# Lists of the first four expert blocks from 11 tiles, and the first block's products between the last tiles' products

## The chip, the cores and the metric

One core of one Trainium2 chip runs the whole program. The time is the device time of that core in microseconds (us), the median of three runs. Times inside the trace count from the start of the profiled span.

## What is computed

Two batches of 1024 tokens, 256 wide. Each token goes through cross attention over 77 context rows (16 heads of 16), a small mixing layer with a norm ahead of it, and a layer of eight experts of which each token takes its best two:

```python
x = x + xattn(_layernorm(x), ctx, ctx, mask, ...)
x = x + ffn(_layernorm(x), ...)
# in ffn:
h = x + layer_norm(x) @ attn_w.T
t = layer_norm(h)
logits = t @ gate_w.T
top_vals, top_idx = top_k(logits, 2);  rw = softmax(top_vals)
for e in range(8):
    oe = (silu(t @ gate_proj[e].T) * (t @ up_proj[e].T)) @ down_proj[e].T
    out = out + comb[:, e:e+1] * oe          # comb: rw at the chosen experts
return h + out
```

## The kernel before

**Tiles.** The 2048 tokens are 16 tiles of 128. One pipeline (`tiles` on every engine, driven by `pipeline`, L158) takes a tile through nine stages; the stage names of L127 are lags, in steps: LN1 0, XT 1, QK 2, PV 3, PROJ 4, LN2 5, MIX 6, LIST 7, SCATTER 8. So step 6 works on the scores of tile 4 and on the projection of tile 2. Each engine runs its own list of instructions in order and waits on semaphores. In the first steps VectorE also does work for all tiles at once: `moments_x(g)` (L1204: mean and variance of four tiles of x, L1208 and L1211) at steps 3, 4 and 5, `add_bias` (L1245) at steps 4, 5 and 6, `constants()` (L1248) and `chunk_values()` (L1219) at step 3.

**Lists.** For each tile TensorE makes the router's logits (`logits`, L1580), VectorE picks two experts (`choices`, L1114 to L1127, the last of it `chosen`), TensorE ranks the tokens inside each expert (`ranks`, L1538), GpSimd adds the tile to the running count (`chosen_so_far`, L663 to L673) and writes token and weight into `lists` in HBM with two indirect transfers (`scatter`, L675). The rows to be gathered (`z2`) and the sums to be added to (`x_sb`, `sum_of`, L659) are stored to HBM by SyncE.

**First four blocks.** An expert block is 128 list rows. There are 36 (`USUAL_BLOCKS`), in order of expert. The first `SOON` = 4 blocks belong to expert 0 and are filled from the lists as they stand after the first `SOON_TILES` = 13 tiles: SyncE waits for the scatters of those tiles (L558), loads four list blocks (L560), and GpSimd gathers their rows (`soon_places`, L749; `gather_rows`, L759). If expert 0 had fewer than 512 rows by then, `missing` (L1061) pads the gap, and this is counted into the blocks. Tiles from `SOON_TILES` on are "late" (L419): they have buffers of their own for their list entries.

**Drain.** After the pipeline each engine has a hand-written order, `drain` (GpSimd L711, ScalarE L942, VectorE L1298, TensorE L1710), in which the rest of the last tiles and the start of blocks 0 and 1 (`b0`, `b1`) stand between each other. `rows_T` (L1685, L928, L1283) transposes a block's rows and splits them into high and low parts; `gate_up(half, block, slot, (0,))` makes half of the gate product in six matmuls, `(1,)` the same half of the up product; `silu_of` (L936) and `act_of` (L1291) follow. In before the order on TensorE is:

```python
projection(t15); z_T(t14); z2_T(t13); mixing(t14); z_T(t15); logits(t13)
pe.wait_ge(place_done, SOON_TILES)
rows_T(b0); mixing(t15); z2_T(t14); ranks(t13)
gate_up(0, b0, slot, (0,)); logits(t14); gate_up(0, b0, slot, (1,))
z2_T(t15); ranks(t14); rows_T(b1); gate_up(1, b0, slot, (0,)); logits(t15)
gate_up(1, b0, slot, (1,))
```

**Blocks.** Then `experts_` runs: at step `it` TensorE makes the gate and up products of block it-1, transposes and multiplies by the down weights (L1799 to L1805) for block it-2, and transposes the rows of block `it`. The down products of block n wait for `y_done` n, that is for VectorE's `weighted` of block n-1 (L1439), which adds to `so_far`, the sums gathered by GpSimd (`gather_sums`, L767). GpSimd's `serve` (L793) loads the list of a block, gathers its rows, writes the finished block back to the output (L817) and gathers `so_far`, one after the other; block 4's list (`load_list`, L830) is loaded only when all lists are complete (L789). VectorE computes the tables of the blocks (`block_counts` L1365, `block_rows`, `row_table`, `block_tables` L1395, `due_tables` L1410) at steps 2 and 3; ScalarE and VectorE read from them which weights to split.

Of the kernel before, what the change touches and what calls it, by code (L numbers as in the profile page):

```python
# [46 lines left out]
SOON, SOON_TILES = 4, 13  # L47
# [123 lines left out]
def xattn_moe(nc, x, ctx, mask, wqT, wkT, wvT, woT, awT, gwT, columns, bv, bo, slot_rows, experts, out):  # L171
    with ExitStack() as stack:
# [199 lines left out]
        iota_done, router_const = sem("iota_done"), sem("router_const")  # L372
        listed = [sem(f"listed{i}") for i in range(2)]
# [27 lines left out]
        def ranks_of(tile):  # L401

            n = number(tile)
            if not isinstance(n, int) or n < TILES + STEPS_BEHIND - LIST:
                return ranks_ps
            return bank[7][:, EXPERTS:2 * EXPERTS] if n == TILES - 1 else ranks_ps if n >= SOON_TILES else bank[6][:, 0:EXPERTS]
# [186 lines left out]
        def _(pool):  # L593
# [81 lines left out]
            def scatter(t):  # L675
                wait_apart(pool, pair_done, number(t) + 1, pool_met)
                for k in range(TOPK):
                    nc.gpsimd.indirect_dma_start(
                        lists, bass.IndirectOffsetOnAxis(ap=pos_of(t)[:, k:k + 1], axis=0),
                        pair_of(t)[:, k, :], None, bounds_check=LIST_ROWS - 1).then_inc(listed[t[1]], 16)  # L680
# [30 lines left out]
            def drain():  # L711
                t10, t11, t12, t13, t14, t15 = (tile(n) for n in range(TILES - 6, TILES))
                scatter(t10)
                chosen_so_far(t11)
                scatter(t11)
                chosen_so_far(t12)
                scatter(t12)
                root(1, t14, xf_done, TILES - 3)
                root(3, t13, z2_done, TILES - 4)
                root(1, t15, xf_done, TILES - 2)  # L720
                soon_places()
                gather_rows(0, 0)
                root(3, t14, z2_done, TILES - 3)
                gather_rows(1, 1)
                chosen_so_far(t13)
                root(3, t15, z2_done, TILES - 2)
                scatter(t13)
                chosen_so_far(t14)
                sum_of(t12)
                sum_of(t13)  # L730

                pool.wait_ge(z2_out[0], 16 * TILES // 2)
                pool.wait_ge(tT_ps, TILES - 1)
                gather_rows(2, 2)
                chosen_so_far(t15)
                sum_of(t14)
                sum_of(t15)
                scatter(t14)
                scatter(t15)
                pool.wait_ge(z2_out[1], 16 * TILES // 2)  # L740
                pool.wait_ge(tT_ps, TILES)
                gather_rows(3, 3)
                soon_sums()

# [43 lines left out]
            for par in range(2):  # L788
                pool.wait_ge(listed[par], 16 * TOPK * TILES // 2)  # L789
                pool.wait_ge(z2_out[par], 16 * TILES // 2)  # L790
            pool.wait_ge(acc_out, 16 * (TILES - SOON_TILES))
# [46 lines left out]
        def _(act_e):  # L838
# [103 lines left out]
            def drain():  # L942
# [10 lines left out]
                o_out(t15)  # L953
                u_out(t14)
                t_out(t13)
                u_out(t15)
                rows_T(b0)
                shares(t13)
                t_out(t14)
                silu_of(b0, 0)  # L960
                t_out(t15)
                rows_T(b1)
# [17 lines left out]
            def experts_(it, only=None):  # L980
# [19 lines left out]
                if number_is(it, SOON - 1):  # L1000
                    act_e.wait_ge(due_done, 1)
                    late, early = due_late(act_e, it, held), due_early(act_e, it, held)
# [8 lines left out]
        def _(dve):  # L1011
# [117 lines left out]
            def tiles(it):  # L1129
# [68 lines left out]
                for g in range(2, len(X_PARTS)):  # L1198
                    if number_is(it, PV + g - 2):
                        moments_x(g)  # L1200
                if number_is(it, PV):
                    constants()
# [95 lines left out]
            def drain():  # L1298
# [26 lines left out]
                second_rows(t13)  # L1325
                first_rows(t15)
# [6 lines left out]
                rows_T(b0)  # L1333
# [3 lines left out]
                listing(t13)  # L1337
                second_rows(t15)
                choices(t14)
                act_of(b0, 0)  # L1340
                places(t14)
                picks(t14)
                rows_T(b1)
# [66 lines left out]
            def due_tables():  # L1410
# [6 lines left out]
                                             expert_f[0:1, 1:EXPERTS].unsqueeze(1).to_broadcast([1, J, EXPERTS - 1]), ALU.mult))  # L1417
                with nc.allow_low_precision(reason="one of seven is not 0: a whole number under 8"):
# [8 lines left out]
            def experts_(it, only=None):  # L1427
# [17 lines left out]
                if number_is(it, 3):  # L1445
                    block_tables()
# [15 lines left out]
                if number_is(it, 2):  # L1462
                    row_table()
                if number_is(it, SOON - 1):
                    due_tables()
                    due = due_late(dve, it, held), due_early(dve, it, held)
# [8 lines left out]
        def _(pe):  # L1475
# [234 lines left out]
            def drain():  # L1710
# [16 lines left out]
                projection(t15)  # L1727
                z_T(t14)
                z2_T(t13)
                mixing(t14)  # L1730
                z_T(t15)
                logits(t13)

                pe.wait_ge(place_done, SOON_TILES)
                rows_T(b0)
                mixing(t15)
                z2_T(t14)
                ranks(t13)
# [4 lines left out]
                gate_up(0, b0, slot, (0,))  # L1743
                logits(t14)
                gate_up(0, b0, slot, (1,))
                z2_T(t15)
                ranks(t14)
                rows_T(b1)
                gate_up(1, b0, slot, (0,))
# [102 lines left out]
```

## Time and profile before

| | us |
|---|---|
| median of three runs | 558.07 (558.04 to 558.34) |
| profiled execution, its time | 553.56 |
| profiled execution, its span | 552.0 |
| TensorE busy in the span | 510.8 (93%) |
| VectorE, ScalarE, GpSimd busy | 340.7, 262.9, 262.2 |
| mean granted TensorE clock | 0.968 of full |

The tile pipeline fills the first 166 us, the drain goes to about 197 us, the blocks take the rest. A row of a timeline is: start, duration, engine, line, operation, output<-inputs, shapes, count, and in square brackets the engine's idle time before it with what ended it. A row of the chain of waits is: start, duration, and the engine or transfer that the end hung on in that time. The profiled execution was 4.5 us faster than the median of the three runs.

### The profile page before, as it was taken

Reading aid. Unit: us, or ns where it says so; the run is one execution under the profiler, and the core shown is the slowest. Engines: PE = TensorE matmul, PEld = TensorE weight load, DVE = VectorE, ACT = ScalarE, POOL = GpSimd, SP = SyncE. Lnnn points to the kernel's source line nnn. Section 1 sums busy time; section 2 is a strip of 40 time slices with the busy share of each in tenths; the row PEclk is TensorE's granted clock in tenths of the full one; section 3 lists DMA queues with packets and bytes.
Section 4 is the critical chain, followed back from the end, with each engine's and each line's share of the span. In section 5 each row is a group of like instructions: output and inputs, shape, how many; then the busy total and the mean of one; then the engine's idle time right before and its main releaser. Section 6 shows DMA issues by size and latency. Waiting matters only on the chain.

```text
span 552.0 us, 13710 instructions
## 1 busy us (share of the span) xinstructions
PE 510.8 (93%) x3389; PEld 443.2 (80%) x3390; DVE 340.7 (62%) x804; ACT 262.9 (48%) x526; POOL 262.2 (48%) x430
## 2 busy tenths in 40 slices
PE   4688999999998898899999999999999999999992
PEld 4466888888876687788888888988888888989892
DVE  3788878888886585244586475366343484567531
ACT  1536866667563452232583363255332463456320
POOL 3133344587786574464336454345444444542312
PEclk9899988999998698899999999999999999999998
DMA  7820010010100156641102664441261111540000
GB/s 250 258 120 21 20 40 19 20 38 20 39 21 11 50 110 183 205 164 33 35 29 81 209 201 139 142 152 48 87 209 38 48 38 39 155 151 23 21 18 28
DMA packets 22376, 48.47 MB, mean 88 GB/s; under 512 B 8816, under 2 KB 14066, under 8 KB 22211
## 3 DMA queue, kind: packets, MB, share of 16 engines
q1 hardware_dynamic: 13432, 34.40, 19.1%
q0 software_dynamic: 7232, 13.19, 8.2%
q10 hardware_dynamic: 1675, 0.46, 0.5%
q8 instruction: 14, 0.23, 0.2%
q14 instruction: 23, 0.19, 0.2%
HBM read 39.30 MB, written 9.78 MB: 89 GB/s over the span
## 4 chain that ended last, share of the span: by engine, by line
PE 67%; DVE 10%; issue 7%; DMA 7%; POOL 4%; ACT 3%; POOLq 1%; DVEq 0%; SPq 0%; ACTq 0%
PE psum L1670 16%; PE psum L1671 16%; PE psum L1672 16%; PE psum L1785 5%; PE psum L1522 4%; PE psum L1506 3%; DVE s_max L1138 2%; DMA lists<-pair,pos 2%; PE psum L1501 2%; PE psum L1638 2%; DMA so_far<-out_x,add_at 1%; PE psum L1607 1%; PE psum L1690 1%; ACT tT L876 1%; DVE s_sb L1144 1%
## 5 line engine op out<-in xcount | busy, mean ns | idle before, releaser
L1670 PE MATMUL psum<-split_w,tb_hi 128*128 x288 | 117.0, 406 | 0.8 <-issue 0.8
L1671 PE MATMUL psum<-split_w,tb_hi 128*128 x288 | 112.9, 392 | 0.0
L1672 PE MATMUL psum<-split_w,tb_lo 128*128 x288 | 112.6, 391 | 0.0
L940 ACT ACTIVATE silu<-psum 128x512 f32<-128x512 f32 x72 | 43.1, 598 | 120.7 <-PE psum L1672 110.3
L1453 DVE TENSOR_TENSOR aT_lo<-psum,aT_hi 128x512 fp32r<-128x512 f32 x72 | 46.4, 686 | 73.3 <-ACT aT_hi L995 72.2
L1670 PE MATMUL psum<-split_w,aT_hi 128*128 x288 | 85.4, 296 | 6.7 <-DVE aT_lo L1453 6.7
L817 POOL DMA_INDIRECT out_x<-o_sb,add_at x36 | 37.5, 1042 | 101.3 <-DVE o_sb L1439 94.3
L1671 PE MATMUL psum<-split_w,aT_hi 128*128 x288 | 82.6, 287 | 0.0
L1672 PE MATMUL psum<-split_w,aT_lo 128*128 x288 | 82.6, 287 | 0.0
L1670 PEld LDWEIGHTS psum<-split_w,tb_hi 128*128 128x128 f32 x288 | 54.5, 189 | 11.2 <-issue 1.3
L1672 PEld LDWEIGHTS psum<-split_w,tb_lo 128*128 128x128 f32 x288 | 54.2, 188 | 11.5
L1670 PEld LDWEIGHTS psum<-split_w,aT_hi 128*128 128x128 f32 x288 | 56.0, 194 | 7.9 <-issue 7.8
L1671 PEld LDWEIGHTS psum<-split_w,tb_hi 128*128 128x128 f32 x288 | 54.5, 189 | 8.7
L1296 DVE TENSOR_TENSOR act<-psum,silu 128x512 f32<-128x512 f32 x72 | 48.8, 685 | 19.5 <-issue 19.3
L995 ACT ACTIVATE aT_hi<-psum 128x512 fp32r<-128x512 f32 x72 | 39.1, 596 | 40.7 <-PE psum L1785 39.8
L1671 PEld LDWEIGHTS psum<-split_w,aT_hi 128*128 128x128 f32 x288 | 56.2, 195 | 0.1
L1672 PEld LDWEIGHTS psum<-split_w,aT_lo 128*128 128x128 f32 x288 | 56.1, 195 | 0.0
L762 POOL DMA_INDIRECT rows<-z_rows,gather_at x36 | 41.5, 1152 | 30.5 <-POOL gather_at L805 28.7
L1017 DVE TENSOR_TENSOR split_w<-split_w x42 | 48.9, 1221 | 4.6 <-ACT split_w L976 4.6
L769 POOL DMA_INDIRECT so_far<-out_x,add_at x36 | 37.1, 1030 | 30.4 <-issue 20.9
L1439 DVE SCALAR_TENSOR_TENSOR o_sb<-psum,blk,so_far 128x256 f32<-128x256 f32 x36 | 17.3, 481 | 51.1 <-PE psum L1672 25.4
L933 ACT ACTIVATE xnT<-psum,vecs 128x128 f32<-128x128 f32 x72 | 29.1, 456 | 35.0 <-PE psum L1690 35.0
(182 smaller groups left out, 949.2 us busy)
## 6 DMA issues: line engine op xcount, KB each, us to landing
split_w<-in_experts SPq DMA_DIRECT2D x28, 768.0 KB
split_w<-in_experts SPq DMA_DIRECT2D x1, 3072.0 KB
z_rows<-rows SPq DMA_DIRECT2D x16, 128.0 KB, 1.7
out_x<-x_sb SPq DMA_DIRECT2D x16, 128.0 KB, 1.7
x_sb<-in_x SPq DMA_DIRECT2D x3, 512.0 KB, 8.4
rows<-z_rows,gather_at POOLq DMA_INDIRECT x36, 3.0
so_far<-out_x,add_at POOLq DMA_INDIRECT x36
out_x<-o_sb,add_at POOLq DMA_INDIRECT x36
```

The source lines that it names most:

```text
L762: nc.gpsimd.indirect_dma_start(zg[:, place_, :], None, z2_rows, bass.IndirectOffsetOnAxis(ap=gather_at[:, place_, :], axis=0), bounds_chec ...
L769: nc.gpsimd.indirect_dma_start(so_far[:, par, :], None, out_rows, bass.IndirectOffsetOnAxis(ap=add_at[:, par, :], axis=0), bounds_check=TO ...
L817: nc.gpsimd.indirect_dma_start(out_rows, bass.IndirectOffsetOnAxis(ap=add_at[:, c.par, :], axis=0), y[:, c.par, :], None, bounds_check=TOK ...
L933: nc.scalar.activation(tbT[:, a.par, k, :], bank[6][:, k * P:(k + 1) * P], ACT.Identity, bias=vecs[:, b2_c, k:k + 1], scale=vecs[:, g2_c, ...
L940: nc.scalar.activation(silu[:, half, :], bank[2 * half], ACT.Silu).then_inc(silu_done, 1)
L995: nc.scalar.activation(aT_hi[:, 4 * half:4 * half + 4, :], bank[4 + half], ACT.Copy).then_inc(aTh_done, 1)
L1017: nc.vector.tensor_tensor(low(slot, part), low(slot, part).bitcast(F32), high(slot, part).bitcast(F32), ALU.subtract).then_inc(w_ready, 1)
L1296: nc.vector.tensor_tensor(act[:, half * 512:half * 512 + 512], bank[1 + 2 * half], silu[:, half, :], ALU.mult).then_inc(act_done, 1)
L1453: nc.vector.tensor_tensor(aT_lo[:, 4 * half:4 * half + 4, :], bank[4 + half].rearrange("p (i t) -> p i t", i=4), aT_hi[:, 4 * half:4 * hal ...
L1670: nc.tensor.matmul(dst, hi, w_hi, start=first, stop=False)
L1671: nc.tensor.matmul(dst, hi, w_lo, start=False, stop=False)
L1672: return nc.tensor.matmul(dst, lo, w_hi, start=False, stop=last)
```

## The change

`SOON_TILES` goes from 13 to 11. The scatters of the late tiles (now 11 to 15) count on a semaphore of their own, for which GpSimd waits ahead of block 4's list. In `drain` the order changes on four engines. In the first steps `moments_x` and `constants` stand one step earlier. In the blocks, `block_tables` moves from the start of step 3 to the end of step 2, the first four instructions of `due_tables` move ahead of the low part of block 1's activations in step 3 (`first_dues`), and one of two table readings of step 3 goes.

```diff
-SOON, SOON_TILES = 4, 13
+SOON, SOON_TILES = 4, 11
...
-            return bank[7][:, EXPERTS:2 * EXPERTS] if n == TILES - 1 else ranks_ps if n >= SOON_TILES else bank[6][:, 0:EXPERTS]
+            return bank[7][:, EXPERTS:2 * EXPERTS] if n == TILES - 1 else ranks_ps if n >= TILES - 3 else bank[6][:, 0:EXPERTS]
...
-                        pair_of(t)[:, k, :], None, bounds_check=LIST_ROWS - 1).then_inc(listed[t[1]], 16)
+                        pair_of(t)[:, k, :], None, bounds_check=LIST_ROWS - 1).then_inc(listed_late if late(t) else listed[t[1]], 16)
...
@@ GpSimd, drain
                 chosen_so_far(t12)
-                scatter(t12)
+                soon_places()
+                gather_rows(0, 0)
                 root(1, t14, xf_done, TILES - 3)
                 root(3, t13, z2_done, TILES - 4)
                 root(1, t15, xf_done, TILES - 2)
-                soon_places()
-                gather_rows(0, 0)
                 root(3, t14, z2_done, TILES - 3)
                 gather_rows(1, 1)
                 chosen_so_far(t13)
                 root(3, t15, z2_done, TILES - 2)
+                scatter(t12)
+                chosen_so_far(t14)
                 scatter(t13)
-                chosen_so_far(t14)
-                sum_of(t12)
-                sum_of(t13)
 
                 pool.wait_ge(z2_out[0], 16 * TILES // 2)
                 pool.wait_ge(tT_ps, TILES - 1)
                 gather_rows(2, 2)
                 chosen_so_far(t15)
-                sum_of(t14)
-                sum_of(t15)
+                for t in (t12, t13, t14, t15):
+                    sum_of(t)
                 scatter(t14)
-                scatter(t15)
                 pool.wait_ge(z2_out[1], 16 * TILES // 2)
                 pool.wait_ge(tT_ps, TILES)
                 gather_rows(3, 3)
                 soon_sums()
+                scatter(t15)
...
             for par in range(2):
-                pool.wait_ge(listed[par], 16 * TOPK * TILES // 2)
                 pool.wait_ge(z2_out[par], 16 * TILES // 2)
+            pool.wait_ge(listed_late, 16 * TOPK * (TILES - SOON_TILES))
...
@@ ScalarE, drain
                 o_out(t15)
+                rows_T(b0)
                 u_out(t14)
                 t_out(t13)
                 u_out(t15)
-                rows_T(b0)
                 shares(t13)
                 t_out(t14)
                 silu_of(b0, 0)
+                rows_T(b1)
                 t_out(t15)
-                rows_T(b1)
                 silu_of(b0, 1)
...
@@ ScalarE, step 3 of the blocks (VectorE the same)
-                    late, early = due_late(act_e, it, held), due_early(act_e, it, held)
+                    late, early = None, due_early(act_e, it, held)
...
@@ VectorE, tiles
-                    if number_is(it, PV + g - 2):
+                    if number_is(it, QK + g - 2):
                         moments_x(g)
-                if number_is(it, PV):
+                if number_is(it, QK):
                     constants()
...
@@ VectorE, drain
                 second_rows(t13)
+                rows_T(b0)
                 first_rows(t15)
                 kept_rows(t15)
                 mixed(t14)
...
                 choices(t13)
                 second_rows(t14)
-                rows_T(b0)
                 mixed(t15)
                 mixed_stats(t15)
                 norm_moments(3, t15)
                 listing(t13)
+                act_of(b0, 0)
                 second_rows(t15)
+                rows_T(b1)
                 choices(t14)
-                act_of(b0, 0)
                 places(t14)
                 picks(t14)
-                rows_T(b1)
                 choices(t15)
                 act_of(b0, 1)
...
@@ VectorE, blocks
-                if number_is(it, 3):
-                    block_tables()
+                if number_is(it, SOON - 1):
+                    first_dues()
...
                     row_table()
+                    block_tables()
...
@@ TensorE, drain
                 projection(t15)
+
+                pe.wait_ge(place_done, TILES - 3)
+                rows_T(b0)
                 z_T(t14)
                 z2_T(t13)
                 mixing(t14)
-                z_T(t15)
-                logits(t13)
-
-                pe.wait_ge(place_done, SOON_TILES)
-                rows_T(b0)
-                mixing(t15)
-                z2_T(t14)
-                ranks(t13)
 
                 pe.wait_ge(w_ready, PARTS)
                 pe.wait_ge(tbl_done, 1)
                 slot = slot_at(b0)
                 gate_up(0, b0, slot, (0,))
+                z_T(t15)
+                logits(t13)
+                mixing(t15)
+                gate_up(0, b0, slot, (1,))
+                z2_T(t14)
+                ranks(t13)
+                rows_T(b1)
                 logits(t14)
-                gate_up(0, b0, slot, (1,))
+                gate_up(1, b0, slot, (0,))
                 z2_T(t15)
                 ranks(t14)
-                rows_T(b1)
-                gate_up(1, b0, slot, (0,))
                 logits(t15)
                 gate_up(1, b0, slot, (1,))
```

## Rows read from the trace of the kernel before

**Rows 1.** Timeline of TensorE, 213 to 240 us, rows with idle time.
```profile
227.99 0.38 PE L1670 MATMUL psum<-split_w,aT_hi 128*128 x1 [1.99 <-DVE aT_lo L1453]
239.80 0.38 PE L1670 MATMUL psum<-split_w,aT_hi 128*128 x1 [0.57 <-DVE aT_lo L1453]
```
**Rows 2.** Timeline of VectorE, 199 to 250 us, the sum of block 2.
```profile
237.42 0.48 DVE L1439 SCALAR_TENSOR_TENSOR o_sb<-psum,blk,so_far 128x256 f32<-128x256 f32 x1 [7.25 <-DMA so_far<-out_x,add_at]
```
**Rows 3.** Chain that ended last, in order of time, 200 to 240 us.
```profile
202.52 5.83 DMA lists<-pair,pos
...
210.15 3.88 DMA blk<-lists
...
233.49 3.80 DMA so_far<-out_x,add_at
```
**Rows 4.** Timeline of VectorE, first 50 us.
```profile
22.16 0.80 DVE L1138 TENSOR_REDUCE s_max<-psum 128x8 f32<-128x616 f32 x1 [2.58 <-PE psum L1607]
...
26.58 1.40 DVE L1208 BATCH_NORM_STATS2 stats_x<-x_sb 128x6 f32<-128x256 f32 x4
...
29.25 0.26 DVE L1037 RECIPROCAL o_rec<-psum 128x16 f32<-128x16 f32 x1
...
48.83 1.40 DVE L1208 BATCH_NORM_STATS2 stats_x<-x_sb 128x6 f32<-128x256 f32 x4
```
**Rows 5.** Timeline of TensorE, around 51 us.
```profile
51.28 0.44 PE L1501 MATMUL psum<-ident,o_sb 128*128 128x128 f32 x2 [1.55 <-DVE o_sb L1042]
```
**Rows 6.** Chain that ended last, in order of time, 160 to 200 us.
```profile
175.36 2.59 DMA lists<-pair,pos
...
182.21 3.01 DMA rows<-z_rows,gather_at
```
**Rows 7.** Timeline of GpSimd, 160 to 210 us.
```profile
167.77 0.98 POOL L678 DMA_INDIRECT lists<-pair,pos  x1 [0.30 <-issue]
...
190.69 1.13 POOL L678 DMA_INDIRECT lists<-pair,pos  x1 [0.55 <-issue]
...
193.41 1.54 POOL L661 TENSOR_TENSOR x_sb<-x_sb,h 128x256 f32<-128x256 f32 x2
195.12 1.09 POOL L762 DMA_INDIRECT rows<-z_rows,gather_at  x1 [0.16 <-issue]
...
196.82 0.17 POOL L673 COPY pair<-tokens 128x2 int32<-128x2 int32 x1
...
207.35 1.01 POOL L769 DMA_INDIRECT so_far<-out_x,add_at  x1 [0.30 <-DMA lists<-pair,pos]
```
**Rows 8.** Timeline of TensorE, 175 to 191 us.
```profile
175.76 1.13 PE L1506 MATMUL psum<-wo,oT 128*128 128x256 f32 x4 [0.47 <-ACT oT L863]
...
180.19 2.08 PE L1506 MATMUL psum<-aw,uT 128*128 128x256 f32 x4
...
188.80 0.49 PE L1670 MATMUL psum<-split_w,tb_hi 128*128 x1 [0.61 <-issue]
...
190.29 0.51 PE L1506 MATMUL psum<-gw,tT 128*128 128x8 f32 x4
```
**Rows 9.** Timeline of ScalarE, 189 to 193 us.
```profile
189.01 1.28 ACT L940 ACT_TABLE_LOAD   x1
190.49 0.60 ACT L940 ACTIVATE silu<-psum 128x512 f32<-128x512 f32 x1 [0.19 <-PE psum L1672]
192.54 0.81 ACT L876 ACTIVATE tT<-psum,vecs 128x128 f32<-128x128 f32 x2 [1.45 <-PE psum L1501]
```
**Rows 10.** Timeline of VectorE, 192 to 193 us.
```profile
192.03 0.17 DVE L1127 TENSOR_TENSOR chosen<-hot 128x8 bf16<-128x8 f32 x1
192.40 0.69 DVE L1296 TENSOR_TENSOR act<-psum,silu 128x512 f32<-128x512 f32 x1 [0.20 <-PE psum L1672]
```
**Rows 11.** Stretches: TensorE busy (instructions), granted clock, DMA share, GB/s.
```profile
183.00:186.00 3.00, 0.99 (x5) 0.50 0.15 46
...
216.00:219.00 3.00, 3.00 (x16) 0.50 0.59 212
```

More of the change, by code:

```diff
@@ L372, in xattn_moe @@
         iota_done, router_const = sem("iota_done"), sem("router_const")
+        listed_late = sem("listed_late")
         listed = [sem(f"listed{i}") for i in range(2)]
@@ L1408, in block_tables, with first_dues @@
                 dve.sem_inc(tab_done, 1)
-            def due_tables():
+            def first_dues():
                 step(nc.vector.tensor_scalar(due[:, 0:EXPERTS - 1], ahead[:, 2:EXPERTS + 1], -2.0, None, ALU.add))
@@ L1417, in due_tables @@
                                              expert_f[0:1, 1:EXPERTS].unsqueeze(1).to_broadcast([1, J, EXPERTS - 1]), ALU.mult))
+            def due_tables():
                 with nc.allow_low_precision(reason="one of seven is not 0: a whole number under 8"):
@@ L1463, in experts_ @@
                     row_table()
+                    block_tables()
                 if number_is(it, SOON - 1):
                     due_tables()
-                    due = due_late(dve, it, held), due_early(dve, it, held)
+                    due = None, due_early(dve, it, held)
                 if is_due(it, c, has):
```

## The prediction, made before the changed kernel was run

> **What bounds the kernel now.** I read four views. The timeline of TensorE in the blocks' stage shows hardly a pause; of its idle times two last 1.99 us (the one shown and one at 214.7 us) and one ends at 239.80 us after 0.57 us [rows 1]. All end with the low part of the activations on VectorE, so the question is what VectorE waited for. Its timeline says it: ahead of 239.80 us it stood still for 7.25 us until `so_far` of block 2 had come from HBM, at 237.4 us [rows 2]. The chain of waits takes this back along GpSimd: the last scatter of the lists (issued 202.52 us, landed 5.83 us later), block 4's list at 210.15 us, block after block served, the gather of `so_far` for block 2 at 233.49 us with 3.80 us to land [rows 3]. From 240 us on TensorE works almost without a stop. So, up to 240 us, **the end hangs on GpSimd's queue**, and TensorE has some slack under it: the two stops of 1.99 us are hidden. GpSimd's own rows in the drain [rows 7] show what delays that queue.
>
> All times below are those of the trace of before; the gain at the start is subtracted at the end.
>
> **Start of the kernel: -1.55 us.** `moments_x` and `constants` each move a step earlier. The work moved into step 2 starts in before at 26.58 us and ends where the next instruction starts, at 29.25 us: 2.67 us. It goes into a wait of 2.58 us [rows 4], so it costs 0.1 us at most. In step 3 the next four tiles' moments take its place (nothing gained, as the attention product was awaited there). The last group goes from the end of step 5 to that of step 4, where another stood. What is gained is step 5's 1.40 us of statistics and the aggregations behind them [rows 4]: VectorE comes earlier to the instruction that TensorE awaits for 1.55 us [rows 5]. I take 1.55; the bounds are 0 (another wait fills it) and 1.6. SyncE's extra zero rows for two more tiles go out in its idle time, and the padding arithmetic moved to tile 11 is two tiny instructions on VectorE ahead of a product it awaits: nothing each.
>
> **Block 0's rows come earlier: about 7.5 us, which is not the gain.** From the second scatter of the last needed tile (175.36 us) to the landed rows (182.21 + 3.01 = 185.22) are 9.86 us [rows 6]. After the change tile 10 is the last needed, its second scatter is at 167.77 us [rows 7], so the rows are there at 177.6 us; the projection of tile 15 ends at 175.76 + 1.13 = 176.9 [rows 8]. SyncE holds tile 11's and 12's rows behind that wait until about 172.3 us; their next users come after 178.
>
> **The new drain, by hand.** A half run of gate or up takes 190.29 - 188.80 = 1.5 us at full clock; four row products took 1.13 us at full and 2.08 us at half clock, a factor 1.84, so 2.7 us at half [rows 8]. Mixing of tile 14 ends at 182.1, as before. The first gate run stands next, at half clock as in this stretch of before: 184.8. Behind it z_T(t15), 0.44 [rows 5], 185.2; ScalarE 0.81 [rows 9] and 0.2 to hand over, 186.2; mixing(t15) 1.13, 187.3; up run 1.5, 188.8; z2_T(t14), 189.2; t_out(t14) on ScalarE, 190.2. Only now may ScalarE load the silu table and run silu: 189.01 to 191.09 in before, 2.1 us [rows 9], so 192.3. VectorE has `act_of(b0, 0)` **ahead of** `second_rows(t15)` and of `choices(t14)`, and these wait for silu: act 0.69 [rows 10] and 0.2, 193.2; then rows of tile 15 and the two splits of block 1, 256 columns each, some 0.4 each (estimate from the 0.69 for 512 columns), 194.3; the choice of tile 14 took from the logits' end at 190.80 [rows 8] to 192.20 [rows 10], some 1.3: **195.6 instead of 192.2**. TensorE's `ranks(t14)` waits for it and the half block behind it too.
>
> On GpSimd `chosen_so_far(t14)` waits for that choice, and `scatter(t13)`, a gather and `chosen_so_far(t15)` are queued behind it. Scatter, count and copy took from 190.14 (the idle 0.55 ahead of 190.69) to 193.41, 3.3 us; the gather ends 1.26 us after the sums' end at 194.95; count and copy 0.35 [rows 7]: 198.9, 200.2, **200.5 us instead of 196.99** (196.82 + 0.17). Next GpSimd makes four sums instead of two (+1.54) and two scatter instructions less (2 x 1.28, with their idle 0.30 [rows 7]) before it has gathered the first two `so_far`: 208.36 + 3.5 + 1.5 - 2.6 = 210.8. Only then comes `scatter(t15)`, and block 4's list waits for its landing. Second instruction at 210.8 + 0.3 + 1.28 = 212.4.
>
> **Its landing** I bound by 2.59 us (a quiet queue, [rows 6]) and 5.83 us (with weights loading, [rows 3]); the list load in the same stretch took 3.88. I take 4.9, the middle of the two loaded ones: 217.3. The list is asked for 1.8 us after that (208.35 to 210.15 [rows 3]): 219.1 instead of 210.15, **+8.9**. If TensorE regains its clock one run earlier, 1.2 us less for the gate run and a little for the mixing: +7.5. In before it stayed at 0.50 over a stretch busy for only 0.99 of 3 us [rows 11], which the change fills; so I take the middle, +8.2. From block 4's list to `so_far` of block 2 GpSimd's sequence is the same, so 239.80 moves by this too.
>
> *The Trainium skill (DMA: Bandwidth & Descriptors, "Anatomy of one DMA — SWDGE") gives such a small transfer from GpSimd a fixed cost of about 2.0 us; by it the sum would be 2.9 us smaller. The 5.83 us [rows 3] speak against it. The same skill (ScalarE: Activation LUTs, "What ACT_TABLE_LOAD costs") counts 2.66 us for a table switch with its drain, which would add 1.4 us to the silu step; the 1.28 us and no drain [rows 9] speak against it.*
>
> **What else moves.** TensorE's two stops of 1.99 us vanish or shrink, since the tables leave VectorE's path and one table reading goes; both lie before 239.80 us, in slack, and bring nothing while GpSimd is late. The longer stop ahead of that point (about 8 to 10 us) brings the half clock: after the stop of 1.99 us, 3.0 us ran at 0.50, which lost 1.5 us [rows 11]. After 239.80 nothing hides this: +1.5 (0 to 3).
>
> **Sum:** 8.2 - 1.55 + 1.5 = +8.15 us. The profiled execution took 553.56 (span 552.0) and would take 561.7; the median lies 4.5 above it, and I put the difference on the median: 558.07 + 8.15 = 566.2.
>
> **Rivals.**
> - *Small delay.* Landing in 2.6 us (-2.3), clock back early throughout (-2.4 from +8.9, so +4.2), no half clock after the stop: 4.2 - 1.55 = +2.7, 560.7 us. For it: scatters land in 2.59 us on a quiet queue. Against: weights load from about 205 us.
> - *Faster: GpSimd is not late.* Place: the landing of `scatter(t15)`. If it comes by 208.35 us as before, because the choices come as early as the rows of block 0 suggest, only the tables' path counts: the start's 1.55 us and the slack of 0.57 give 556; if block 4's list came earlier still, TensorE would gain both stops and their slow clock, down to 551. It decides at a list delay of 1.6 us. For it: block 0's rows are 7.5 us earlier. Against: GpSimd's order, by which this scatter is last.
> - *No change:* list delay of about 1.5 us, same start: 558.
> - *Not what it says:* with 11 tiles expert 0 could lack rows and padding make a 37th block. Counting the reference's choices for its inputs gives 904 rows of expert 0 in 11 tiles (512 needed) and 36 blocks either way, so this is nearly excluded; it would cost a block, over 9 us: 575.
>
> **Chances:** forecast 0.63, small delay 0.17, faster 0.13, no change 0.05, padding 0.02. Slower by over 0.2% (about what a measurement of this kernel can tell from no change): 0.82; within: 0.05; faster: 0.13. The forecast's own span is 563 to 570.5 (landing 2.6 to 5.8, clock 0 to 3, start 0 to 1.6); with the small delay the range begins at 559.5.
>
> **What would show it.** Right: block 4's list load moves from 210 to 216 us or later; GpSimd's count of tile 15 after 199; VectorE's choice of tile 14 after 194, right behind `act_of`; a TensorE stop of over 5 us before block 3's down products, ended by `so_far`, and a granted clock of 0.50 behind it; 1.5 us less at step 6. Wrong: a list load by 211 us, or no such stop, or a VectorE that isn't held by silu.

## The result and the profile after

The changed kernel took **565.23 us** (median); the ratio to the kernel before, run beside it on the same chip, is **1.0119** (95% interval 1.0069 to 1.0169). Run again later, unaltered, it had a median of 563.25 us and a ratio of 1.0077 (1.0028 to 1.0127). So it is slower by 4 to 7 us. The forecast was 566.2. One of its first four executions took 591.64 us, at a granted clock of 0.832, and is not in the ratio.

The profiled execution took 563.67 us against 553.56: 10.1 us more. That is more than the ratio says, and the first reading is of why. The granted clock over 20 to 36 us stood at 0.50; the columns are stretch, length, TensorE busy (instructions), then weight loads, VectorE, ScalarE, GpSimd, granted clock, DMA share and GB/s:

```profile
20.00:36.00 16.00, 15.15 (x85) 12.19 (x83) 11.11 (x33) 5.61 (x13) 1.62 (x2) 0.50 0.76 267
...
245.00:248.00 3.00, 0.00 (x0) 0.00 (x0) 1.33 (x3) 0.00 (x0) 1.88 (x3) 0.50 0.16 45
248.00:251.00 3.00, 2.90 (x13) 2.90 (x14) 2.27 (x5) 0.00 (x0) 2.04 (x4) 0.50 0.27 88
```

In before the same 16 us had 0.96. But kernels without the start edit have that stretch slow too (0.79 in the one that undoes it, 0.50 in the kernel before with new tables) and one with it has 0.95 (the start edit alone). It falls differently from execution to execution and is not counted for or against the change. To be free of it, I count times in the drain **from the issue of tile 10's second scatter**: 167.77 us in before, 170.11 in after.

What the change did stands in GpSimd's timeline:

```profile
170.11 0.98 POOL L679 DMA_INDIRECT lists<-pair,pos  x1 [0.31 <-issue]
...
192.76 1.13 POOL L679 DMA_INDIRECT lists<-pair,pos  x1 [0.31 <-issue]
194.19 0.98 POOL L679 DMA_INDIRECT lists<-pair,pos  x1 [0.31 <-issue]
197.13 0.19 POOL L670 TENSOR_TENSOR before<-before,chosen 128x8 bf16<-128x8 bf16 x1 [1.95 <-DVE chosen L1126]
...
200.53 1.10 POOL L761 DMA_INDIRECT rows<-z_rows,gather_at  x1 [0.31 <-issue]
201.66 0.21 POOL L670 TENSOR_TENSOR before<-before,chosen 128x8 bf16<-128x8 bf16 x1
...
201.95 1.41 POOL L662 TENSOR_TENSOR x_sb<-x_sb,h 128x256 f32<-128x256 f32 x2
203.32 1.43 POOL L662 TENSOR_TENSOR x_sb<-x_sb,h_late 128x256 f32<-128x256 f32 x2
...
211.32 1.13 POOL L768 DMA_INDIRECT so_far<-out_x,add_at  x1 [0.30 <-issue]
...
214.12 1.00 POOL L679 DMA_INDIRECT lists<-pair,pos  x1 [0.31 <-issue]
220.81 0.60 POOL L746 DMA_DIRECT2D blk<-lists  x1 [5.69 <-issue]
```

The count of tile 14 (197.13) waits 1.95 us for VectorE's choice; the count of tile 15 starts at 201.66; four sums follow, the two gathers of `so_far`, and only at 214.12 the second instruction of tile 15's scatter. GpSimd then stands still for 5.69 us, most of it until that scatter has landed, and block 4's list is loaded at 220.81. Counted from tile 10's scatter that is 50.7 us, where before had 42.4 [rows 3, 7]: **8.3 us later**. The chain of waits takes it on from there:

```profile
214.12 1.00 POOL lists L679
215.13 4.00 issue
219.17 0.05 issue
...
220.81 2.03 DMA blk<-lists
...
231.04 5.22 DMA out_x<-o_sb,add_at
...
242.03 3.56 DMA so_far<-out_x,add_at
```

It has no name for the landing here; I read it as the time from the issue at 214.12 to 219.17, 5.05 us. Block 4's list lands in 2.03 us, the write of block 0 in 5.22 (5.53 in before, from 222.22 us), and the sums of block 2 in 3.56.

Why the choice was late, VectorE shows:

```profile
194.09 0.69 DVE L1295 TENSOR_TENSOR act<-psum,silu 128x512 f32<-128x512 f32 x1 [2.04 <-ACT silu L939]
194.70 0.59 DVE L1028 TENSOR_SCALAR rows<-h_late,mv,rstd 128x256 f32<-128x256 f32 x1
195.22 0.28 DVE L1286 CAST tb_hi<-xnT 128x256 fp32r<-128x256 f32 x1
195.53 0.42 DVE L1288 TENSOR_TENSOR tb_lo<-xnT,tb_hi 128x256 fp32r<-128x256 f32 x1
...
196.87 0.17 DVE L1126 TENSOR_TENSOR chosen<-hot 128x8 bf16<-128x8 f32 x1
```

`act_of(b0, 0)` waits 2.04 us for silu, and the choice of tile 14 comes right behind it and its followers. Silu itself waited for tile 14's transposed rows and the table load, on ScalarE:

```profile
191.34 0.81 ACT L875 ACTIVATE tT<-psum,vecs 128x128 f32<-128x128 f32 x2 [2.04 <-PE psum L1503]
192.17 1.28 ACT L939 ACT_TABLE_LOAD   x1
193.46 0.60 ACT L939 ACTIVATE silu<-psum 128x512 f32<-128x512 f32 x1
```

At the other end of the chain stands TensorE, whose timeline has one long stop, ahead of block 3's down products:

```profile
181.75 0.41 PE L1692 MATMUL psum<-ident,rows 128*128 128x128 f32 x2 [2.67 <-DMA rows<-z_rows,gather_at]
...
183.76 2.07 PE L1508 MATMUL psum<-aw,uT 128*128 128x256 f32 x4 [0.23 <-ACT uT L868]
...
186.37 0.40 PE L1674 MATMUL psum<-split_w,tb_lo 128*128 x1
186.60 0.40 PE L1672 MATMUL psum<-split_w,tb_hi 128*128 x1
...
229.82 0.38 PE L1672 MATMUL psum<-split_w,aT_hi 128*128 x1 [1.26 <-issue]
248.10 0.58 PE L1672 MATMUL psum<-split_w,aT_hi 128*128 x1 [8.52 <-DVE aT_lo L1454]
```

In the place of 0.57 us [rows 1] stand 8.52, ended by VectorE's activations, which had waited for the sum of block 2 and with it for `so_far`:

```profile
245.72 0.48 DVE L1440 SCALAR_TENSOR_TENSOR o_sb<-psum,blk,so_far 128x256 f32<-128x256 f32 x1 [15.07 <-DMA so_far<-out_x,add_at]
```

Behind the stop the granted clock is 0.50 for 3 us (the stretch 248 to 251 above). **The profiled 10.1 us are then:** 2.34 at tile 10's scatter (the slow clock at the start, less what the start edit gave), 5.96 from there to block 3's down products (8.30 between 239.80 and 248.10, less 2.34), and 1.8 behind them (562.1 - 248.10 against 552.0 - 239.80).

### The profile page after: what moved, and what is told of

Same layout as the page of the kernel before. It is cut to its first block, busy times and chain, and to the rows that moved or that the text cites. A ratio compares the mean times of both kernels' runs of the same rounds, so it can differ in the third digit from the quotient of the medians.

```text
span 562.1 us, 13680 instructions
## 1 busy us (share of the span) xinstructions
PE 519.2 (92%) x3389; PEld 448.6 (80%) x3390; DVE 342.5 (61%) x804; ACT 263.6 (47%) x526; POOL 262.8 (47%) x430
## 4 chain that ended last, share of the span: by engine, by line
PE 53%; DMA 3%; issue 3%; POOL 1%; POOLq 1%; DVE 0%; DVEq 0%
PE psum L1672 16%; PE psum L1673 16%; PE psum L1674 16%; PE psum L1787 5%; DMA so_far<-out_x,add_at 1%; PE psum L1692 1%; DMA out_x<-o_sb,add_at 1%; POOLq L454 0%; POOL out_x L816 0%; DMA blk<-lists 0%; POOL blk L799 0%; POOL rows L761 0%; DVE aT_lo L1454 0%; DVE o_sb L1440 0%; POOL lists L679 0%
## 5 line engine op out<-in xcount | busy, mean ns | idle before, releaser
L1672 PE MATMUL psum<-split_w,tb_hi 128*128 x288 | 118.2, 411 | 0.5 <-issue 0.5
L1673 PE MATMUL psum<-split_w,tb_hi 128*128 x288 | 114.1, 396 | 0.0
L1674 PE MATMUL psum<-split_w,tb_lo 128*128 x288 | 114.0, 396 | 0.0
L939 ACT ACTIVATE silu<-psum 128x512 f32<-128x512 f32 x72 | 43.2, 600 | 125.8 <-PE psum L1674 120.6
L1454 DVE TENSOR_TENSOR aT_lo<-psum,aT_hi 128x512 fp32r<-128x512 f32 x72 | 46.4, 686 | 72.6 <-ACT aT_hi L994 71.6
```

Of the source, the lines that this page charges most:

```text
L939: nc.scalar.activation(silu[:, half, :], bank[2 * half], ACT.Silu).then_inc(silu_done, 1)
L1454: nc.vector.tensor_tensor(aT_lo[:, 4 * half:4 * half + 4, :], bank[4 + half].rearrange("p (i t) -> p i t", i=4), aT_hi[:, 4 * half:4 * hal ...
L1672: nc.tensor.matmul(dst, hi, w_hi, start=first, stop=False)
L1673: nc.tensor.matmul(dst, hi, w_lo, start=False, stop=False)
L1674: return nc.tensor.matmul(dst, lo, w_hi, start=False, stop=last)
```

## The experiments

Each kernel is the changed one or the one before with one edit or a few. A ratio is taken against executions of the kernel before made beside it, so it isn't quite the quotient of two medians; the places are those of one profiled execution. What is told apart is the order on GpSimd (where `scatter(t15)` stands), the order on VectorE (the choice behind silu), the start, the tables, and the new order on TensorE, which only the changed kernels have. The executions of one kernel spread widely (the kernel before from 550.7 to 564.7 us), so the ratios carry an interval of 0.3 to 0.6% to either side, and the places in the trace are the sharper measure. They have a spread of their own: in the table below the count of tile 15 lies between 28.8 and 31.1 us in the six kernels that still have the old drain ahead of it.

**1. The choices ahead of `act_of(b0, 0)`** (on the changed kernel, VectorE):

```diff
-                act_of(b0, 0)
                 second_rows(t15)
-                rows_T(b1)
                 choices(t14)
+                act_of(b0, 0)
+                rows_T(b1)
```


> After the change, VectorE's act_of(b0, 0) is put behind second_rows(t15) and choices(t14), so that these no longer wait for silu. My theory (VectorE held by silu, GpSimd's count of tile 14 and 15 late by it, then the list of block 4): the choice of tile 14 ends by 194.5 instead of 197.0 us, GpSimd's count of tile 15 by 199.5 instead of 202.0, block 4's list is asked for 2 to 3 us earlier than in the changed kernel (there 220.8), and the time is 2 to 3 us below the changed kernel's 565.2: 562.5, ratio to before 1.007 to 1.009. Rival (the gate run at half clock ahead of z_T(t15) is the cause, not the order on VectorE): the choice of tile 14 stays within 0.5 us of where it was and the time at 565.

Measured: 1.0053 (1.0003 to 1.0102). The choice of tile 14 ended 25.8 us after tile 10's scatter instead of 26.9, but block 4's list came only 0.9 us earlier (49.8), and only 0.4 earlier than in the changed kernel's second profile (experiment 10). My expectation missed; GpSimd's timeline of this kernel says why:

```profile
191.64 1.21 POOL L679 DMA_INDIRECT lists<-pair,pos  x1 [0.31 <-issue]
193.16 0.98 POOL L679 DMA_INDIRECT lists<-pair,pos  x1 [0.31 <-issue]
194.17 0.21 POOL L670 TENSOR_TENSOR before<-before,chosen 128x8 bf16<-128x8 bf16 x1
...
198.65 0.21 POOL L670 TENSOR_TENSOR before<-before,chosen 128x8 bf16<-128x8 bf16 x1
...
217.28 0.60 POOL L746 DMA_DIRECT2D blk<-lists  x1 [5.53 <-issue]
```

The count of tile 14 has no wait in brackets: the choice (193.23) was there, and GpSimd was still issuing `scatter(t12)`. With VectorE out of the way, **GpSimd's own queue** is next: `scatter(t12)` ahead of the one count, `scatter(t13)` and a gather ahead of the other.

**2. `scatter(t15)` right behind `scatter(t14)`** (on the changed kernel, GpSimd), as in before:

```diff
                 scatter(t14)
+                scatter(t15)
...
                 soon_sums()
-                scatter(t15)
```


> After the change, scatter(t15) goes back ahead of the gather of block 3's rows, as in before. My theory (the landing of the last scatter opens block 4's list): the list is asked for at about 216 instead of 220.8 us (the scatter is issued 5.1 us earlier, the first two gathers of so_far are 2.6 us later), so_far of block 2 lands that much earlier, time 560.5 to 562 against 565.2 of the changed kernel. Rival (TensorE then waits as long for so_far of block 0, which comes later): a stop of over 2 us ahead of block 1's down products at about 216 us, and no gain.

Measured: 1.0003 (0.9970 to 1.0037), 559.62 us median. The list is loaded 46.4 us after tile 10's scatter, 4.3 earlier than in the changed kernel; TensorE's stop ahead of block 3's down products falls from 8.52 to 2.60 us, and one of 3.49 us opens at 217.5 us, where block 0's sum now waits for its `so_far`:

```profile
217.54 0.38 PE L1672 MATMUL psum<-split_w,aT_hi 128*128 x1 [3.49 <-DVE aT_lo L1454]
...
240.85 0.38 PE L1672 MATMUL psum<-split_w,aT_hi 128*128 x1 [2.60 <-DVE aT_lo L1454]
```

So the rival's stop is there, but it didn't eat the gain, which was a little larger than the 560.5 to 562 us that I expected. Most of the loss is gone.

**3. The same edit the other way round** on the kernel before: `scatter(t15)` moved behind `soon_sums()`, and nothing else.


> Before, with scatter(t15) put behind soon_sums in GpSimd's drain and nothing else: one part of the change alone. Theory (the last scatter's landing opens block 4's list, and GpSimd's queue from there sets the start of block 3's down products): the list is asked for some 4.5 us later than 42.4 us behind tile 10's second scatter, a TensorE stop of 4 us or more appears ahead of block 3's down products (0.57 in before), and the time is 3 to 5 us above before, ratio 1.006 to 1.009. Rival (queue order costs nothing, as a shorter landing makes up for it): within 1 us of before.

Measured: 1.0105 (1.0042 to 1.0167), with the list 49.8 us after tile 10's scatter, 7.4 later than before instead of the 4.5 expected. Its GpSimd:

```profile
207.47 0.98 POOL L678 DMA_INDIRECT lists<-pair,pos  x1 [0.31 <-issue]
...
215.03 1.00 POOL L678 DMA_INDIRECT lists<-pair,pos  x1 [0.31 <-issue]
222.88 0.60 POOL L747 DMA_DIRECT2D blk<-lists  x1 [6.85 <-issue]
```
```profile
250.74 0.57 PE L1670 MATMUL psum<-split_w,aT_hi 128*128 x1 [6.70 <-DVE aT_lo L1453]
```

The second instruction of `scatter(t15)` is issued 7.56 us after that of `scatter(t14)` (2.57 in before), and from it to the list are 7.85 us (7.63 in before). That is 5.2 of the 7.4 us; the other 2.2 lie ahead of the edited line (the count of tile 15 came 31.0 us after tile 10's scatter, in before 28.9), so the edit didn't make them. TensorE stopped for 6.70 us at 250.74, with the same matmul and releaser as in the changed kernel. **This one line of the change makes a loss of the same size as the whole change**, as far as the intervals can tell.

**4. Both orders** (edits 1 and 2 together):


> After the change, with both edits: act_of behind the choice of tile 14, and scatter(t15) ahead of block 3's gather. From the traces of the single edits, the first moved the list by only 0.9 us and the second by 4.3. Theory (GpSimd's own queue, with two scatters ahead of the counts, holds the list, not VectorE's order): list at 45.5 to 46 us behind tile 10's second scatter (changed kernel 50.7, before 42.4), ratio to before 0.998 to 1.000. Rival (VectorE's order matters once the scatter is out of the way): list at 44 us or less and ratio 0.994.

Measured: 0.9967 (0.9928 to 1.0006); list at 46.8 us. Against experiment 2 the list isn't earlier in the profiled execution (46.4 there), so the ratio's step from 1.0003 to 0.9967 is within both intervals and not shown to be the choice's doing.

**5. GpSimd's queue put right too** (on top of 4):

```diff
                 root(1, t15, xf_done, TILES - 2)
+                scatter(t12)
                 root(3, t14, z2_done, TILES - 3)
...
                 root(3, t15, z2_done, TILES - 2)
-                scatter(t12)
+                sum_of(t12)
+                sum_of(t13)
                 chosen_so_far(t14)
...
-                for t in (t12, t13, t14, t15):
+                for t in (t14, t15):
```


> The changed kernel with the queue of GpSimd put right, on top of the two orders of a_both: the scatter of tile 12's list goes into GpSimd's gap ahead of the root of tile 14, and the sums of tiles 12 and 13 ahead of the count of tile 14, so that the counts of 14 and 15 wait for VectorE's choices and not for GpSimd's own scatters. Theory (the late list costs the time, and in a_choice_first GpSimd's scatters of tiles 12 and 13 stood ahead of the counts): the count of tile 15 ends its wait about 30.7 us after tile 10's second scatter is issued (changed kernel 31.55, a_choice_first 31.2), the load of block 4's list is issued about 44 us after it (before 42.4, changed 50.7, a_both 46.8), TensorE's stop ahead of block 3's down products is under 3 us, and the ratio to the kernel before is 0.990 to 0.996. Rival (the rest of the loss lies in TensorE's own program, not in the list's time): the list comes no later than 45 us and the ratio stays at that of a_both (0.9967) or above. Second rival (GpSimd's sums delay the count): the list no earlier than 46.8 and the ratio 0.997 or more.

Measured: 0.9931 (0.9883 to 0.9978), 555.30 us median. The list is loaded 42.6 us after tile 10's scatter, as early as in before and 8.1 earlier than in the changed kernel:

```profile
181.81 1.14 POOL L679 DMA_INDIRECT lists<-pair,pos  x1 [0.18 <-issue]
...
192.53 0.20 POOL L670 TENSOR_TENSOR before<-before,chosen 128x8 bf16<-128x8 bf16 x1 [1.10 <-DVE chosen L1128]
...
197.41 0.20 POOL L670 TENSOR_TENSOR before<-before,chosen 128x8 bf16<-128x8 bf16 x1
...
203.21 0.97 POOL L679 DMA_INDIRECT lists<-pair,pos  x1 [0.30 <-issue]
...
210.51 0.59 POOL L748 DMA_DIRECT2D blk<-lists  x1 [1.44 <-issue]
```

`scatter(t12)` went into an idle time at 181.8 us, and the count of tile 14 waits for the choice again. The rival that put the rest of the loss into TensorE's new order (0.9967 or above) isn't borne out, though the interval reaches 0.9978: that order is still in this kernel, and the loss is gone. But it brings nothing either, as TensorE's timeline of this kernel shows:

```profile
240.27 0.58 PE L1674 MATMUL psum<-split_w,aT_hi 128*128 x1 [3.74 <-DVE aT_lo L1456]
```

TensorE was ready at 240.27 - 3.74 = 236.53, or 68.6 us after tile 10's scatter, where in before it was ready after 71.5 (239.80 - 0.57 - 167.77). The new order and the new tables together gave it 2.9 us. The tables alone (experiment 8) gave as much: there TensorE was ready 68.4 us after tile 10's scatter (244.23 - 4.05 - 171.81). So nothing here shows a gain of the new drain order or of the earlier rows of block 0. And TensorE spends the 2.9 us waiting for `so_far`, which comes when it came before (sum of block 2 after 69.95 us, before 69.65).

**6. The start alone** (on the kernel before), run twice:

```diff
-                    if number_is(it, PV + g - 2):
+                    if number_is(it, QK + g - 2):
                         moments_x(g)
-                if number_is(it, PV):
+                if number_is(it, QK):
                     constants()
```


> Before, with moments_x and constants one step earlier and nothing else. My theory: step 6 begins 1.6 us earlier and the previous step up to 0.8, so 1.6 to 2.4 us less time: 556, ratio 0.996 to 0.997, and tile 5's score products come that much earlier than at 60.6 us where the granted clock of 15 to 36 us is the same as in before. Rival (the step's move itself brings the half clock at 20 to 36 us that the changed kernel's profile shows, as VectorE then leaves TensorE other pauses): granted clock 0.5 over 20 to 35 us here too, and 2 to 4 us more time.

> The kernel before with the edit of the start alone, once more. Its first run gave 0.9892, of which the tile steps that the edit shortens explain about 2.4 us (0.8 in the fourth step and 1.6 in the fifth, as the changed kernel's trace shows them), so 0.9957. Theory (2.4 us is all that the edit gives, and 0.9892 was partly the chance of where the granted clock fell): 0.993 to 0.998. Rival (the edit gives more, by keeping the clock at full speed over 20 to 36 us): 0.987 to 0.991 again, with the granted clock at 1.00 in that stretch.

Measured: 0.9892 (0.9845 to 0.9940) and 0.9945 (0.9905 to 0.9984), 554.97 and 554.57 us. TensorE's first score products of tiles 2 to 5 in the first of the two:

```profile
29.74 0.81 PE L1607 MATMUL psum<-k_pair,qT 32*128 32x154 f32 x16
...
38.68 0.81 PE L1607 MATMUL psum<-k_pair,qT 32*128 32x154 f32 x16
...
48.56 0.81 PE L1607 MATMUL psum<-k_pair,qT 32*128 32x154 f32 x16
...
58.65 0.81 PE L1607 MATMUL psum<-k_pair,qT 32*128 32x154 f32 x16
```

In before these start at 29.68, 39.05, 48.91 and 60.58 us; both kernels had nearly full clock in this stretch (0.95 and 0.96 over 20 to 36 us). The three steps took 30.90 us and take 28.91: **2.0 us** less, 1.6 of them in the last step and 0.4 in the first; the second run has the same 28.91. The 2.4 us of my expectation (0.8 and 1.6) compared steps at unlike clocks and is corrected by this. The second expectation's rival, that the edit keeps the clock at full speed early on, isn't borne out: in the second run the clock stood at 0.57 and 0.75 over 20 to 30 us, and the steps behind were as short. Of the ratios, 0.9945 agrees with 2 us; 0.9892 is 4 us more than the trace explains. The medians lie 3.7 and 3.8 us under those of the kernel before beside them (558.66 and 558.41). What makes the gain larger than 2 us stays open.

**7. The start undone** (the changed kernel with the old start).


> After the change, with moments_x and constants back one step later: the start's share of the change. Theory (the start gains, the drain loses): 1.6 to 2.4 us and perhaps more above the changed kernel, ratio to before 1.015 to 1.019, and steps 4 and 5 of the tiles take 9.9 and 11.7 us again, if the granted clock in them is full (9.0 and 10.1 with the change). Rival (the start costs, by a half clock at 20 to 36 us): the time falls below the changed kernel's, ratio under 1.01.

Measured: 1.0187 (1.0139 to 1.0235), list 52.5 us after tile 10's scatter, stop 6.68 us. Slower than the changed kernel, as it must be, and as much as expected by the ratio to the kernel before, but against the changed kernel it is 3.8 us by its first ratio and 6.1 by its second, and 1.9 and 4.3 by the medians' distances from before. That agrees with 2.0 in sign and can't size it. Its list also came 1.8 us later after tile 10's scatter, which the edit doesn't explain.

**8. The tables alone** (on the kernel before: `block_tables` a step earlier, `first_dues` split off, `late` no longer read), and **9. start and tables together**.


> Before, with block_tables at the end of step 2, first_dues ahead of aT_lo in step 3 and one table reading less. My theory: both stops of TensorE (1.99 us at 214.7 and at 228 us) shrink, but the end does not move, since block 2's so_far by GpSimd's queue (237.4 us) sets it: ratio 0.999 to 1.001, with the stop ahead of 239.80 us longer by what the others lose. Rival (the stops are on the path): 2 to 4 us less.

> Before, with the start's edit and the tables' edit and none of the drain's: the candidate that should beat both. Theory: the start's gain (ratio 0.989 alone) with the tables adding nothing as long as GpSimd's queue sets block 3's down products: ratio 0.988 to 0.994. Rival (the two add up, as 0.997 for the tables alone would allow): 0.985 or less.

Measured: 0.9969 (0.9927 to 1.0011) and 0.9974 (0.9932 to 1.0016): no difference that the runs can tell. The stop of 1.99 us at 227.99 [rows 1] is gone in both, and TensorE stops longer ahead of block 3's down products instead (4.05 and 4.83 us). In the first of them:

```profile
244.23 0.38 PE L1673 MATMUL psum<-split_w,aT_hi 128*128 x1 [4.05 <-DVE aT_lo L1455]
```

A stop removed in front of a late transfer is moved, not saved. My expectation for the two together (0.988 to 0.994) missed: that they weren't faster than the start alone isn't explained.

**10. The changed kernel again**, as an anchor.


> The changed kernel once more, unaltered, as an anchor beside the others and for a second profile. If the late list is the cause, its load is again issued 50 to 51.5 us after tile 10's second scatter, TensorE's stop ahead of block 3's down products is 6 to 9 us, and the ratio is 1.010 to 1.015. If the first profile showed an accident, the list's place moves by over 1.5 us.

Measured: 1.0077; list 50.2 us after tile 10's scatter, stop 7.46 us: the list's place repeats within 0.5 us, the stop and the sum of block 2 (76.6 against 75.6) within 1.1, and the ratio is under the band that I gave.

All of them, in us after tile 10's second scatter, from one profiled execution each:

| kernel | count of tile 15 | last scatter | block 4's list | sum of block 2 | ratio |
|---|---|---|---|---|---|
| before | 28.9 | 34.8 | 42.4 | 69.7 | 1 |
| start | 28.8 | 34.7 | 42.0 | 70.7 | 0.9892 |
| start, again | 30.1 | 36.0 | 43.2 | 71.1 | 0.9945 |
| tables | 30.1 | 35.9 | 43.0 | 70.0 | 0.9969 |
| start and tables | 31.1 | 37.0 | 44.5 | 71.3 | 0.9974 |
| changed, queue put right | 29.5 | 35.3 | 42.6 | 70.0 | 0.9931 |
| changed, scatter up | 31.4 | 38.6 | 46.4 | 73.2 | 1.0003 |
| changed, both orders | 32.4 | 39.6 | 46.8 | 73.7 | 0.9967 |
| before, scatter last | 31.0 | 41.9 | 49.8 | 75.2 | 1.0105 |
| changed, choice first | 31.2 | 43.3 | 49.8 | 76.6 | 1.0053 |
| changed, again | 31.3 | 43.6 | 50.2 | 76.6 | 1.0077 |
| changed | 31.6 | 44.0 | 50.7 | 75.6 | 1.0119 |
| changed, old start | 33.8 | 46.1 | 52.5 | 78.1 | 1.0187 |

Kernels with the list up to 44.5 us lie at 0.989 to 1, those from 49.8 on at 1.005 to 1.019, whichever edit put the list there.

## Why the prediction came out, point by point

- **GpSimd's queue sets the time up to block 3's down products: right, and shown** by experiments 2, 3 and 5: its order alone makes the loss on the old kernel and takes it away on the new.
- **List 8.2 us later: measured 8.3**, but its parts don't all stand, so the close number is in part luck. The count of tile 15 was 2.6 us later (predicted 3.5). From there to the last scatter's second instruction 12.5 us instead of 5.8: 6.6 more (predicted 6.4 by my working: two more sums, two scatter instructions less, the gathers ahead). From it to the list 6.7 against 7.6: 0.9 less, as predicted (4.9 for 5.83 in the landing; from the chain of waits it was 5.0).
- **Block 0's rows: missed.** Predicted 9.9 us after the last needed scatter; TensorE had them 11.6 us after it (181.75) and waited 2.67 us for them, a stop that the prediction didn't have; tile 14's mixing ended 1.2 us later for it (183.76 + 2.07, against 180.19 + 2.08 [rows 8], each from its own tile 10). The four list loads were issued as early as in before (2.7 us after the scatter, there 2.6), but landed in 3.4 us instead of 1.8 (medians), and GpSimd waited for the last of them until 177.78, 7.7 us after the scatter instead of 5.9; the gather's own landing was the same (3.03 against 3.01). The two instructions of `scatter(t11)` (173.48 and 174.80) ran beside these loads, which is my guess at the cause; it wasn't tried.
- **The clock of the first gate run: the other half of that.** From 186 us on it ran at full clock (matmuls 0.23 us apart, 186.37 and 186.60), and so gave back the 1.2 us that I had put on this case. The two misses cancelled; the choice of tile 14 came 26.9 us after tile 10's scatter where my working had 27.8, and those 0.9 us lie in smaller steps.
- **VectorE's order holds the choice: right in the trace** (2.04 us for silu, then `chosen`), **but worth less than it seemed**: experiment 1 moved the list by 0.9 us. The prediction named what is queued behind the choice on GpSimd and not what is queued ahead of it: `scatter(t12)` was done hardly 2 us before the late choice came.
- **From the list to `so_far` of block 2 "the same sequence, so it moves by this too": mis-sized.** The list was 8.3 later and the sum of block 2 only 6.0. The load of block 4's list landed in 2.03 us (3.88 in before [rows 3], where two gathers were issued just ahead of it), and `so_far` of block 2 in 3.56 instead of 3.80; the other 0.3 us are the write of block 0. These landings differ between executions: in the changed kernel's second profile they were 2.70, 4.57 and 4.98 us, and the sum of block 2 came 6.9 us later than in before.
- **Half clock behind the stop, +1.5:** 3 us at 0.50, in which matmuls stood 0.21 us apart; in the kernel of experiment 8 the same matmuls stood 0.12 us apart right before the clock fell. 13 of them (the row of stretches) lose 13 x 0.09 = 1.2 us. The mechanism was right, the size 0.3 less. It too differs between executions: in the second profile the same 24 down products took 5.28 us (248.22 to 253.50) and not 4.27 (248.10 to 252.37), 1.0 us more.
- **Start, -1.55:** 2.0 at equal clock. The step that I named gave its 1.6; the 0.4 in the step of tile 2 I had costed at nothing.
- **Two stops vanish or shrink and bring nothing: right.** In their places after has 0.51 us (212.23) and 1.26 (229.82 above, ended by nothing that the profile shows), and experiments 8 and 9 gained nothing by it.
- **The sum with what was measured:** 6.0 + 1.2 - 2.0 = +5.2 us, between the +7.2 and +4.8 of the two medians' differences (565.23 - 558.06, and 563.25 - 558.41). The forecast's +8.15 was 2.2 too much in the way from the list to the sum of block 2, 0.45 in the start and 0.3 in the clock. By the second profile the same sum is 6.9 + 2.2 - 2.0 = +7.1 us. So the two traces put the change 1 to 3 us under the forecast, and that the first median lay within 1 us of 566.2 is partly luck: by the second ratio the 558.07 us of before become 562.4, just under the forecast's own span of 563 to 570.5.
- **The rivals.** Small delay fell with the landing (5.0, not 2.6); its other half, a clock that is back earlier, came. No change fell too, as the list was 8.3 us late and not 1.5. The faster case didn't come: the choices were later, not earlier. Padding: the changed kernel's run has no 37th block's time in it (314.0 us from block 3's down products to the end, 312.2 before).

On the landing, the Trainium skill (DMA: Bandwidth & Descriptors, "Anatomy of one DMA — SWDGE") states about 2.0 us of fixed cost. The load of block 4's list, issued 1.6 us after the last transfer ahead of it had landed, agrees (220.81, 2.03 us; 2.70 in the kernel's second profile), while the scatter of the same kernel took 5.0 with weights loading beside it: for the sum the row with the load beside it was the one to take. The Trainium skill (ScalarE: Activation LUTs, "What ACT_TABLE_LOAD costs") counts 2.66 us for a switch with its drain. The trace doesn't agree, and the measurement decides: in after the rows' activation ends at 192.15 and silu starts at 193.46, so the switch cost 1.3 us, with a load of 1.28 as in [rows 9].

**A version that beats both:** the start edit alone (0.9945 and 0.9892) and the changed kernel with its queues put right (0.9931) are faster than before, by 3 to 6 us by their ratios, and can't be told from each other. The first is two edited lines, and the second has the start edit in it, so no run shows that the rest of the change gains anything.

## What to carry to other kernels

When work is moved between two engines' products in a hand-written drain, follow the longest transfer chain behind it first: on the queue that feeds it, the last thing issued sets everything, and one scatter put behind three gathers cost about 1% of this kernel's time (experiment 3). List what stands ahead of an awaited instruction on its own queue as well as what it waits for; taking the one wait away only shows the other. And compare two traces from a common event in the middle, since a slow clock in the first 36 us moved everything behind it by more than the start edit did.

## What the runs showed of the hardware

- The granted clock's slow stretches fell differently in executions of like kernels: over 20 to 36 us 0.50 in after, 0.63 in the same kernel's second profile, 0.96 in before. From the first score products of tile 1 to those of tile 2 took 12.28 us in after (20.44 to 32.72) and 8.60 in before. The kernel before spread from 550.7 to 564.7 us over 29 runs.
- One load from GpSimd landed in 2.03 us (2.70 in the second profile) when the transfer ahead of it had landed 1.6 us before, and in 3.88 behind two gathers; scatters landed in 2.59 [rows 6], 5.0 and 5.83 us. The wait for the last scatter in experiment 3 was 6.85 us.
- A stop of 8.52 us, and also one of 3.74, was followed by matmuls at half clock, one of 2.60 (experiment 2) was not; 3 us of it cost 1.2 us in after.
